# Layer 1 norm: six places for differences, roots behind moments, two loads on ScalarE's queue

**Trace summary.** How to read it: one execution, slowest core, us unless ns; L and a number is a source line. 1 busy time by engine, 2 the same in 40 slices (tenths; PEclk the granted TensorE clock), 3 DMA queues, 4 the chain that set the end, 5 groups by cost and what they waited for, 6 DMA issues and landing times.

```text
span 1548.4 us, 22622 instructions; the slowest of 8 cores (1540.5 to 1548.4 us)
## 1 busy us (share of the span) xinstructions
PE 1457.5 (94%) x7243; PEld 651.4 (42%) x7384; DVE 711.4 (46%) x1218; ACT 647.2 (42%) x909; POOL 238.8 (15%) x311
## 2 busy tenths in 40 slices
PE   4999999999999999999999997959999999999998
PEld 3543444444443444444444443424344444444443
DVE  3544645546325355556462221465720422466555
ACT  2523454545444444545454533444543023533330
POOL 1101010110101110110100110033600000433230
PEclk9999999999999999999999999979999999999999
DMA  8644555555465555555545575584310300122222
GB/s 166 141 97 80 111 116 109 118 117 112 100 140 119 110 127 117 117 108 119 110 101 106 99 150 119 161 204 170 111 55 1 55 1 10 46 75 69 68 82 89
DMA packets 91138, 158.93 MB, mean 103 GB/s; under 512 B 19528, under 2 KB 32072, under 8 KB 89616
## 3 DMA queue, kind: packets, MB, share of 16 engines
q0 software_dynamic: 31600, 54.54, 22.6%
q1 hardware_dynamic: 59136, 102.91, 21.5%
q10 hardware_dynamic: 288, 0.03, 0.0%
HBM read 186.53 MB, written 25.43 MB: 137 GB/s over the span
## 4 chain that ended last, share of the span: by engine, by line
PE 81%; DMA 9%; DVE 4%; issue 3%; ACT 2%; SPq 1%; POOL 0%; DVEq 0%; ACTq 0%; POOLq 0%
PE PS L794 20%; PE PS L804 9%; PE PS L1014 7%; PE PS L984 7%; PE PS L854 6%; PE PS L728 6%; PE PS L837 4%; PE PS L994 4%; PE PS L967 4%; PE PS L957 4%; PE PS L924 3%; PE PS L707 3%; DMA WV<-Wv0b 3%; PE PS L912 2%; DMA recs<-rc 2%
## 5 line engine op out<-in xcount | busy, mean ns | idle before, releaser
L1382 ACT ACTIVATE ET<-PS,negB 128x1024 bf16<-128x1024 f32 (+1 forms) x320 | 311.8, 1025 | 286.4 <-PE PS L837 286.0
L794 PE MATMUL PS<-XN,WR 128*128 128x512 bf16 x1494 | 354.7, 379 | 14.5 <-DVE PB L1101 6.0
L794 PEld LDWEIGHTS PS<-XN,WR 128*128 128x128 bf16 x1536 | 142.4, 98 | 197.8 <-issue 44.0
L804 PE MATMUL PS<-H,WR 128*128 128x512 bf16 x745 | 178.6, 382 | 12.9 <-DVE WVS L1136 8.1
L1371 ACT ACTIVATE TH<-PS 128x512 f32<-128x512 f32 x128 | 76.4, 597 | 166.8 <-PE PS L794 106.4
L854 PE MATMUL PS<-ET,VX 128*65 128x512 bf16 (+3 forms) x640 | 144.4, 348 | 0.0
L728 PE MATMUL PS<-XN,WR 128*128 128x512 bf16 x496 | 118.0, 382 | 4.7 <-DVE nm L1078 2.3
L1101 DVE SCALAR_TENSOR_TENSOR PB<-TH,PS 128x512 bf16<-128x512 f32 x96 | 65.9, 688 | 121.8 <-ACT TH L1371 121.8
L804 PEld LDWEIGHTS PS<-H,WR 128*128 128x128 bf16 x768 | 71.4, 98 | 106.5 <-issue 30.2
L1014 PE MATMUL PS<-ET,VO 128*128 128x512 bf16 x501 | 114.0, 379 | 1.5 <-DVE FT L1294 0.9
L1105 DVE SCALAR_TENSOR_TENSOR H<-PS,PB 128x512 bf16<-128x512 f32 x96 | 66.3, 690 | 72.1 <-PE PS L794 72.1
(11 more groups left out here) (136 smaller groups left out, 1626.9 us busy)
## 6 DMA issues: line engine op xcount, KB each, us to landing
WLAND<-WselT SPq DMA_DIRECT2D x128, 256.0 KB, 3.7
WR<-wgb POOLq DMA_DIRECT2D x48, 256.0 KB, 3.9
WR<-wub POOLq DMA_DIRECT2D x48, 256.0 KB, 3.6
WR<-wdb POOLq DMA_DIRECT2D x48, 256.0 KB, 5.0
XL<-x SPq DMA_DIRECT2D x16, 512.0 KB, 6.0
RB<-recs SPq DMA_DIRECT2D x64, 128.0 KB, 3.6
X<-x1park SPq DMA_DIRECT2D x32, 256.0 KB, 3.8
outT<-X SPq DMA_DIRECT2D x32, 256.0 KB, 2.5
```

Of the source, the lines that this page charges most:

```text
L794: mm = t.matmul(FB(n), W[:, k, :], XN[:, k, ds(hf * 1024 + b * 512, 512)], start=(k == 0), stop=(k == EC - 1))
L804: mm = t.matmul(FB(n), W[:, k, :], H[:, hc, ts(b, 512)], start=(hc == 0), stop=(hc == HCH - 1))
L1382: s.activation(ET[:, g % 2, a, :, c0:512], PS3[:, 2 * a:2 * a + 2, c0:512], AF.Exp, bias=negB[:, 2 * hp + a:2 * hp + a + 1], scale=0.125). ...
```

**Old kernel.**

- time, median of 3: 1556.91 us (1555.93 to 1557.14)
- the profiled execution: its time, its span: 1549.97 us, 1548.4 us
- TensorE busy (PE): 1457.5 us, 94%
- VectorE, ScalarE, GpSimd busy: 46%, 42%, 15%
- chain that ended last: PE 81%, DMA 9%, DVE 4%, issue 3%, ACT 2%
- PE busy in tenths, slices 25 to 28 of 40 (38.7 us each, counted from 1): 7, 9, 5, 9
- 1014 to 1041 us: PE, DVE, ACT, POOL busy: 10.83, 19.81, 11.88, 14.42 us of 27

**Reference program.**

```
# two layers, x is [8, 2048, 1024]; one batch element to a core
xn = layernorm(x)                                   # (x - mean) / sqrt(var + 1e-5)
s  = causal softmax attention(xn), 16 heads, then @ Wo + bo
g  = silu(ffn(xn))                                  # gate/up/down, int8 weights as int32
x1 = x + s * g
xn = layernorm(x1)
q, k, v = xn @ Wq + bq, xn @ Wk + bk, xn @ Wv + bv
attn = softmax(exp(-(|q|^2 + |k|^2 - 2 q.k)))
s  = (attn @ v) @ Wo + bo
g  = silu(mixture of 8 adapters(xn))
out = x1 + s * g
```

**Patch.**

- The differences x1 - mean get six places (TD0 to TD5) instead of two that alternate; the four new ones lie at 153 to 161 KB, so the keys K1 become four buffers of 512 tokens, placed elsewhere.
- GpSimd first makes the six differences for VectorE, then chunks 3 and 7.
- In blocks 0 and 2 the moments follow copy pair 9 (25) instead of 10 (26), and the roots follow the moments with no copy pair between; VectorE takes the variance before `gated(11)` (`gated(27)`), and in block 0 scales one chunk per step from r = 12.
- SyncE asks for the next block's quarters in the order 0, 2, 1, 3.
- The x chunks and the gates of block 0 are requested by ScalarE, at the same group numbers, no longer by SyncE.

```diff
-    TD = ar.place("TD", [128, 2, 512], F32, 137 * KB)
+    TD = [ar.place(f"TD{i}", [128, 512], F32, at * KB)
+          for i, at in enumerate((137, 139, 153, 155, 157, 159))]
...
-    K1 = [ar.place("K1a", [128, EC, 1024], BF16, 145 * KB),
-          ar.place("K1b", [128, EC, 1024], BF16, 0)]
+    K1 = [ar.place(f"K1{n}", [128, EC, 512], BF16, at * KB)
+          for n, at in enumerate((145, 0, 8, 153))]
...
-            for q, (own, pool) in enumerate(((2, 0), (3, 1), (5, 1), (6, 2))):
+            for q, own, pool in ((0, 2, 0), (2, 5, 0), (1, 6, 1), (3, 6, 2)):
                 e.wait_ge(l_sub, 6 * (n - 2) + own)
...
-            for oc in range(EC):
-                if oc in POOL_OC:
...
-                d = 6 * n + DVE_OC.index(oc)
-                if d >= 2:
-                    e.wait_ge(l_xn, d - 1)
-                e.tensor_tensor(TD[:, d % 2, :], X1[n % 2][:, oc, :], MB[:, :], ALU.subtract
+            for i, oc in enumerate(DVE_OC):
+                if n:
+                    e.wait_ge(l_xn, 6 * (n - 1) + i + 1)
+                e.tensor_tensor(TD[i][:, :], X1[n % 2][:, oc, :], MB[:, :], ALU.subtract
                                 ).then_inc(l_sub, 1)
+            for p, oc in enumerate(POOL_OC):
+                p += 2 * n
+                if p:
+                    e.wait_ge(l_xp, p)
+                e.tensor_tensor(TDP[:, :], X1[n % 2][:, oc, :], MB[:, :], ALU.subtract
+                                ).then_inc(l_sp, 1)
+                e.wait_ge(l_sp, p + 1)
+                e.wait_ge(l_rs, n + 1)
+                e.tensor_tensor(XN1[:, oc, ts(n, 512)], TDP[:, :], RSTD[:, :], ALU.mult
+                                ).then_inc(l_xp, 1)
...
         for r in range(1, 16):
+            if r == 11:
+                variance(0)
             gated(r)
             residual(r - 1)
             if r == 8:
                 reciprocals(4 * HP - 1)
-            if r == 11:
-                variance(0)
-            if r >= 13:
-                scale(0, r - 13)
+            if r >= 12:
+                scale(0, r - 12)
         residual(15)
-        for i in range(3, 6):
+        for i in range(4, 6):
             scale(0, i)
...
         for r in range(17, 32):
+            if r == 27:
+                variance(2)
             gated(r)
             residual(r - 1)
...
-            if r == 27:
-                variance(2)
...
+            if g in (144, 145, 148, 149):
+                s.wait_ge(f_mm, LAST_XN + 1)
+                q = (144, 145, 148, 149).index(g)
+                s.dma_start(out=X1[0][:, ts(q, 2), :], in_=xT_d[0, :, ts(q, 2), :]
+                            ).then_inc(d_x1[0][q], 16)
+            if g == 154:
+                s.wait_ge(f_ev, UNIT["bm", HP, 0] + 1)
+                for i4 in range(4):
+                    s.wait_ge(d_gsp[i4], 16 * 4)
+                s.dma_start(out=GB[0][:], in_=g_d[0]).then_inc(d_g[0], 16)
...
         for r in range(16):
             copies(r)
-            if r == 10:
+            if r == 9:
                 moments(0)
-            if r == 11:
                 roots(0)
...
-            if r == 26:
+            if r == 25:
                 moments(2)
-            if r == 27:
                 roots(2)
```

More of the change, by code:

```diff
@@ L524, in run_sync @@
                             ).then_inc(d_bvb, 16)
[L525 to L532, removed]
             if s == NG:
@@ L656, in run_gpsimd @@
             e.wait_ge(l_mb, n + 1)
-            for oc in range(EC):
-                if oc in POOL_OC:
[L659 to L668, removed]
-                d = 6 * n + DVE_OC.index(oc)
-                if d >= 2:
-                    e.wait_ge(l_xn, d - 1)
-                e.tensor_tensor(TD[:, d % 2, :], X1[n % 2][:, oc, :], MB[:, :], ALU.subtract
-                                ).then_inc(l_sub, 1)
+            for i, oc in enumerate(DVE_OC):
+                if n:
+                    e.wait_ge(l_xn, 6 * (n - 1) + i + 1)
+                e.tensor_tensor(TD[i][:, :], X1[n % 2][:, oc, :], MB[:, :], ALU.subtract
+                                ).then_inc(l_sub, 1)
+            for p, oc in enumerate(POOL_OC):
[8 more added lines that the diff above has]
+                                ).then_inc(l_xp, 1)
         e.wait_ge(g1_mm, 32)
@@ L983, in s_unit @@
             for j in range(EC):
-                mm = t.matmul(BK(s % 4), K1[kt // 8][:, j, ts(kt % 8, 128)], Q1[n // 2][:, j, ts(n % 2, 512)],
+                mm = t.matmul(BK(s % 4), K1[kt // 4][:, j, ts(kt % 4, 128)], Q1[n // 2][:, j, ts(n % 2, 512)],
                               start=(j == 0), stop=(j == EC - 1))
@@ L1222, in scale @@
             v.wait_ge(l_sub, d + 1)
-            v.tensor_mul(XN1[:, DVE_OC[i], ts(n, 512)], TD[:, d % 2, :], RSTD[:, :]
+            v.tensor_mul(XN1[:, DVE_OC[i], ts(n, 512)], TD[i][:, :], RSTD[:, :]
                          ).then_inc(l_xn, 1)
@@ L1230, in k_square @@
                 v.wait_ge(k1_ev, n * EC + oc + 1)
-                v.tensor_mul(SQK[:, oc, :], K1[n // 2][:, oc, ts(n % 2, 512)],
-                             K1[n // 2][:, oc, ts(n % 2, 512)]).then_inc(k1_sq, 1)
+                v.tensor_mul(SQK[:, oc, :], K1[n][:, oc, :], K1[n][:, oc, :]
+                             ).then_inc(k1_sq, 1)
         gated(0)
         for r in range(1, 16):
+            if r == 11:
+                variance(0)
             gated(r)
@@ L1441, in keys @@
             s.wait_ge(k1_mm, u + 1)
-            s.activation(K1[n // 2][:, oc, ts(n % 2, 512)], BK(DK_BANK["k", u]), AF.Identity,
+            s.activation(K1[n][:, oc, :], BK(DK_BANK["k", u]), AF.Identity,
                          bias=bL1[:, 1, oc:oc + 1]).then_inc(k1_ev, 1)
```

**Forecast.** TensorE is busy almost everywhere, so only a gap in its own work counts: the entry to k0, limited afterwards by GpSimd and VectorE. 1556.9 - 4.7 = 1552.2 us, other terms nothing; range 1547.5 to 1556.5.

**Outcome.** Change in run time: -0.29%.

| | before | after |
|---|---|---|
| time, median of 20 runs each | 1556.12 us | 1551.64 us |
| ratio to before | | 0.9971, 95% interval 0.996 to 0.9983 |
| the profiled execution: its time, its span | 1549.97, 1548.4 us | 1554.02, 1552.3 us |
| spans of the eight cores in it | 1540.5 to 1548.4 us | 1533.8 to 1552.3 us |

A forecast was written before the change was run, and what follows sets the result against it.

The forecast's parts named there:

- the first key stage (k0) starts sooner: Entry to k0: starts at about 1036 instead of 1040.86, some 4.7 us earlier.
- Means about 2 us earlier and the reciprocal root about 5: Ahead of k0: means start at about 1016.2, not 1018.15; RSTD comes about 5 us before its 1025.26.
- GpSimd and VectorE hold each other up: Ahead of k0: subtractions take 1.25 to 1.72 us, products 1.75; GpSimd ends at about 1034.4, VectorE near 1036.
- The idle of about 9 us that is left: Ahead of k0: TensorE still idles about 9 us, so first matmuls stay slow; nothing given for them.
- Nothing gained in block 2: Under k1: the same moves act there, but k1 doesn't need them; nothing gained.
- The warning that roots directly behind the moments hold back copies: Norm sums, d14 and d30 stall 1 to 2.5 us each, k0 no earlier: 1559 us; slower by over 0.2% 0.07.
- The transfers on ScalarE's queue, put at nothing: ScalarE's queue: the five transfers fall where ScalarE waits for TensorE; worth nothing.

**Why the prediction was right.**

The change takes about 4.5 us off (ratio 0.9971, 0.996 to 0.9983). The prediction took off 4.7 us, at the same place.

- Main cause, as forecast: the first key stage (k0) starts sooner. From the first output-projection matmul (d0) to the first key matmul it took 49.8 us before and 44.5 after, 5.3 us less, on the mean of eight cores; the gap right ahead fell from 13.2 to 8.3 us. With the change but the loads left with SyncE, the ratio was 0.9972 and that stage took 44.3 us.
- Means about 2 us earlier and the reciprocal root about 5: on the cores read it was 1.3 and 4.5 us, counted from the first d0 matmul.
- "GpSimd and VectorE hold each other up", and VectorE ends last: shown. The prediction put GpSimd's end at 43.2 us after the first d0 matmul and VectorE's near 44.8; they came at 42.2 and 44.6 on the core read. GpSimd began later than forecast and took 15.9 us for its ten operations instead of 17.5. With the differences for VectorE cut to 32 of 512 columns the stage fell to 41.3 us. VectorE's product of two SBUF tensors took 1.75 us beside GpSimd and 0.68 alone, its residual 1.08 and 0.68, while its gate, which takes one input from PSUM, took 0.74 beside GpSimd's row of differences. The Trainium skill (SBUF — State Buffer, "Who interferes with whom") says that a VectorE instruction with two SBUF inputs contends with a GpSimd instruction that reads SBUF, and that one with at most one SBUF input, outside the modes that use both ports, does not; by that rule products and residuals stretch and gates don't, and the trace agrees.
- The idle of about 9 us that is left keeps the first key matmuls slow: right. The first four took 1.87 us before and after.
- Nothing gained in block 2: right only as a sum, +0.4 us from the first matmul of k1 to the adapter gates, and in that lucky. Two effects of about 2 us lie in it. The earlier roots alone cut that stage from 46.6 to 44.7 us, the six places alone raised it to 48.4. Under k1 TensorE waits for norm sums that hang on VectorE's residuals, and the places let GpSimd work without a break just then. The prediction asked what k1 needs and not what else TensorE does beside it.
- The warning that roots directly behind the moments hold back copies: seen, and small. TensorE waits 2.1 to 2.4 us once, ahead of the seventh unit of d1 (d14), on the two cores read; before, it waited 1.5 us ahead of the eighth and 1.4 behind it. In d3 it is one wait of 1.6 us before and after.
- The transfers on ScalarE's queue, put at nothing: right in the sum by luck, with a wrong reason. They don't vanish in ScalarE's idle time; they move DMA traffic. Late in layer 0's attention the softmax sums go out to memory and back, and VectorE waits for them. Asked for earlier, the quarters of x load the DMA engines in just that time (busy 0.90 of it instead of 0.48, mean of eight cores), and TensorE's wait behind VectorE grew from 3.6 to 8.0 us; with the first two quarters asked for behind the round trip it was 3.6 again. TensorE's next wait, behind the store of the merged weights, fell from 5.2 to 0.9 us. Moving the loads alone gave a ratio of 1.0016 (1.0003 to 1.0029).

Given the earlier roots, the six places are worth nothing by the stages: they take 1.5 us off the entry to k0 and add 2.3 us under k1, and from d0 to the adapter gates the kernel with the earlier roots alone took 143.3 us, the whole change 144.1. The times of the two weren't compared in enough runs to say more.

**What to carry to other kernels.**

Where two engines share what they read through, giving one of them more buffers lets it run ahead, and it then takes time from the other; count the stretched operations of both before crediting the earlier start, and look at every stage that the same code runs in. Loads that are moved to another queue are moved in time too: look for the small round trips that an engine sits on while they run. When the span of one execution says little, compare stage lengths core by core.

**What was not expected of the hardware.**

A round trip through memory of two 2 KB stores and a 4 KB load took 8.0 us before and 13.2 us with a 512 KB load asked for ahead of it and another in it (core 1; 6.7 and 10.2 us on the mean of eight cores), although those loads were requested on another engine's queue. TensorE's granted clock over the first 5.5 us of k0 was 0.50 to 0.76 by core, on the mean 0.59 before, behind an idle gap of 13.2 us, and 0.64 after, behind 7.0 to 8.5 us (0.50 is the lower of its two levels, 1.2 GHz). The shorter gap gave little back: k0 to d2 took 17.4 us before and 17.1 after. With the differences cut short, two cores had a gap of 3.9 us, and their first four matmuls took 1.10 and 1.67 us; on the six with 5.5 us they took 1.87.
